# A two-layer graph network on one core: node update without idle products, destination windows turned one tile later, single homes in even tiles

### What does this kernel compute?

```python
# layer 0
flow_fwd = concat([x[dst], x[src], edge_attr], 1); dest dst
flow_bwd = concat([x[src], x[dst], edge_attr], 1); dest src
flow = relu(flow_in @ Wf1 + bf1) @ Wf2 + bf2          # 80 -> 64 -> 64
flow_total = segment_sum(flow, dest, num_segments=3125)
x = layernorm(x + relu(flow_total @ Wn1 + bn1) @ Wn2 + bn2)
# layer 1
neigh_mean = segment_sum(x[src], dst) / max(count, 1)
x = layernorm(x + relu(concat([x, neigh_mean], 1) @ W + b))
```

### What does the change do?

Three things change. The `idle_products` (28 bf16 matmuls whose result nobody reads) are taken out of the node update. Turning a stage's window (`turn_window`), adding it (`add_window`) and the waits that belong to them come one tile later, with a new wait of `sums` for the window's copy at the first tile of each later stage; the copy itself (`copy_window`) stays where it was. The 25 blocks of a stage of one home are cut into tiles of 4, 4, 4, 4, 3, 3, 3 where they were 4, 4, 4, 4, 4, 4, 1; the number of tiles stays at 234. The turn at which a stage's rows are built and loaded moves one tile back as well.

```diff
-TILES = [(s, j, min(NB, j + 4 // len(homes)) - j) for s, homes in enumerate(SUPERS) for j in range(0, NB, 4 // len(homes))]
+SIZES = {4: [1] * NB, 2: [2] * 12 + [1], 1: [4, 4, 4, 4, 3, 3, 3]}
+TILES = [(s, sum(SIZES[len(homes)][:t]), nj) for s, homes in enumerate(SUPERS) for t, nj in enumerate(SIZES[len(homes)])]
...
-            row_turn.setdefault(FIRST_OF[s] + min(tiles_here, 4) + n * max(0, tiles_here - 5) // max(1, until - first), []).append(m)
+            row_turn.setdefault(FIRST_OF[s] + min(tiles_here, 5) + n * max(0, tiles_here - 6) // max(1, until - first), []).append(m)
...
 # vector program
-        for k in range(NT + 3):
-            if k - 3 in LAST_OF:
-                add_window(LAST_OF.index(k - 3))
+        for k in range(NT + 4):
+            if k - 4 in LAST_OF:
+                add_window(LAST_OF.index(k - 4))
...
 # tensor program, pre(k)
-            if k - 2 in LAST_OF:
-                pe.wait_ge(s_wina, LAST_OF.index(k - 2) + 1)
+            if k - 3 in LAST_OF:
+                pe.wait_ge(s_wina, LAST_OF.index(k - 3) + 1)
...
 # sums(k)
             if k >= 1:
                 pe.wait_ge(s_acc, k)
+            if k == FIRST_OF[s] and s:
+                pe.wait_ge(s_winc, s)
...
 # turn_window(s)
             pe.wait_ge(s_winc, s + 1)
-            pe.wait_ge(s_Ac, min(NT, LAST_OF[s] + 2))
+            pe.wait_ge(s_Ac, min(NT, LAST_OF[s] + 3))
...
-        for k in range(NT + 3):
+        for k in range(NT + 4):
             if k < NT:
                 turn(k)
-            if k - 3 in LAST_OF:
-                turn_window(LAST_OF.index(k - 3))
+            if k - 4 in LAST_OF:
+                turn_window(LAST_OF.index(k - 4))
...
-        def idle_products(n):
-            for _ in range(n):
-                nc.tensor.matmul(bank[0][:, 0:A_WIDE[STORED]], ident_b[:, :], A_in[0][:, 0, 0:A_WIDE[STORED]], start=True, stop=True)
...
                 nc.tensor.matmul(bank[6 + q % 2][0:HID, 0:w], W21[:, :], hT[:, q % 2, 0:w], start=True, stop=True).then_inc(s_u, 1)
-                idle_products(2)
...
                 last.then_inc(s_second, 1)
-                idle_products(2)
```

### Where does the old version spend its time?

How to read it: one execution, slowest core, us unless ns; L and a number is a source line. 1 busy time by engine, 2 the same in 40 slices (tenths; PEclk the granted TensorE clock), 3 DMA queues, 4 the chain that set the end, 5 groups by cost and what they waited for, 6 DMA issues and landing times.

```text
span 1204.9 us, 44645 instructions
## 1 busy us (share of the span) xinstructions
PE 1019.6 (85%) x18373; PEld 952.3 (79%) x18381; DVE 898.6 (75%) x3294; ACT 708.5 (59%) x1300; POOL 785.2 (65%) x817
## 2 busy tenths in 40 slices
PE   4685627999977996799999999989798999888996
PEld 3573527999977996799999999989798989886554
DVE  8688877887865785588787888867788887775435
ACT  2530004776754674577777777756577777776251
POOL 2777777777777777777777777777777777600000
PEclk9655657999998997899999999989899999998598
DMA  5471102223312321222212412150222111103291
GB/s 207 148 259 25 31 17 68 76 55 78 81 39 52 85 58 34 60 73 68 66 49 48 120 46 55 38 130 16 50 41 42 38 34 30 34 11 156 96 266 18
DMA packets 148153, 87.27 MB, mean 72 GB/s; under 512 B 82811, under 2 KB 145131, under 8 KB 147560
## 3 DMA queue, kind: packets, MB, share of 16 engines
q1 hardware_dynamic: 120844, 70.54, 20.9%
q0 software_dynamic: 25792, 13.26, 4.8%
q10 hardware_dynamic: 1308, 0.55, 0.2%
HBM read 39.93 MB, written 44.33 MB: 70 GB/s over the span
## 4 chain that ended last, share of the span: by engine, by line
POOL 52%; PE 22%; issue 18%; DVE 5%; ACT 2%; DMA 1%; POOLq 0%; ACTq 0%; DVEq 0%; SPq 0%
POOL placed L585 52%; PE bank L1422 4%; PE bank L1301 3%; PE bank L1305 3%; PE bank L1303 3%; PE bank L1330 2%; PE bank L1282 1%; PE bank L1336 1%; ACT hid L686 1%; DVE hot L997 1%; PE bank L1386 1%; DVE hid L1010 1%; DVE bank L1005 1%; PE bank L1396 1%; PE bank L1375 1%
## 5 line engine op out<-in xcount | busy, mean ns | idle before, releaser
L585 POOL DMA_INDIRECT placed<-rows,places x797 | 772.7, 969 | 258.7 <-issue 242.8
L997 DVE TENSOR_SCALAR hot<-number,tile 128x128 bf16<-128x128 uint16 x1800 | 344.0, 272 | 36.2 <-DMA tile<-placed 36.2
L1301 PE MATMUL bank<-V,hotT 128*128 128x128 bf16 x2700 | 301.2, 221 | 0.0
L1303 PE MATMUL bank<-U,hotT 128*128 128x128 bf16 x2700 | 300.7, 221 | 0.0
L1305 PE MATMUL bank<-Cw,rowT 128*128 128x128 bf16 x2700 | 300.4, 221 | 0.0
L1005 DVE SCALAR_TENSOR_TENSOR bank<-bank,hid 128x512 f32<-128x512 f32 (+2 forms) x234 | 160.7, 687 | 149.6 <-ACT hid L686 145.7
L676 ACT ACTIVATE hotT<-bank 128x1024 bf16<-128x1024 bf16 (+2 forms) x234 | 230.7, 986 | 43.9 <-issue 39.7
L692 ACT ACTIVATE hid<-bank 128x512 bf16<-128x512 f32 (+2 forms) x234 | 135.9, 581 | 170.4 <-DVE bank L1005 168.9
L686 ACT ACTIVATE hid<-bank 128x512 bf16<-128x512 f32 (+2 forms) x234 | 137.4, 587 | 99.8 <-PE bank L1305 95.7
L1301 PEld LDWEIGHTS bank<-V,hotT 128*128 128x128 bf16 x2700 | 191.8, 99 | 0.7
L1303 PEld LDWEIGHTS bank<-U,hotT 128*128 128x128 bf16 x2700 | 191.1, 99 | 0.0
(11 more groups left out here) (214 smaller groups left out, 1020.5 us busy)
## 6 DMA issues: line engine op xcount, KB each, us to landing
placed<-fill SPq DMA_DIRECT2D x9, 1600.0 KB, 11.2
tile<-placed SPq DMA_DIRECT2D x220, 64.0 KB
placed<-rows,places POOLq DMA_INDIRECT x797
blocks_out<-A SPq DMA_DIRECT2D x20, 490.0 KB
A<-blocks_out SPq DMA_DIRECT2D x4, 2450.0 KB, 12.9
blocks_out<-A SPq DMA_DIRECT2D x10, 540.0 KB
A<-blocks_out SPq DMA_DIRECT2D x2, 2700.0 KB, 16.7
ea_in<-in_edge_attr_dram SPq DMA_DIRECT2D x19, 184.0 KB
```

What stands on the lines that cost most here:

```text
L585: pool.indirect_dma_start(out=placed, in_=rows[:, m % RR, c, :], in_offset=None, out_offset=bass.IndirectOffsetOnAxis(ap=index, axis=0)).t ...
L997: ins = v.tensor_scalar(hot[:, k % RH, side, c, :], number[:, at:at + P], who, None, ALU.is_equal)
L1301: nc.tensor.matmul(to, hotT[:, k % 2, c * P:(c + 1) * P], V[:, j, t, :], start=c == 0 and t == 0, stop=False)
L1303: nc.tensor.matmul(to, hotT[:, k % 2, (n + c) * P:(n + c + 1) * P], U[:, i, t, :], start=False, stop=False)
```

### How long did it take before?

| | |
|---|---|
| time, median of 3 runs | 1204.47 us (1192.04 to 1207.52) |
| profiled execution, its own time | 1206.8 us |
| profiled execution, span | 1204.9 us |
| PE busy | 1019.6 us (85%) |
| DVE busy | 898.6 us (75%) |
| ACT busy | 708.5 us (59%) |
| POOL busy | 785.2 us (65%), 797 scatters of 969 ns |
| chain that ended last | POOL 52%, PE 22%, issue 18%, DVE 5%, ACT 2%, DMA 1% |
| idle products (L1375) | 28, at 1105 to 1139 us |

### Did it help?

Run time went down by 0.61%.

The changed kernel takes 1196.55 us (median of 20 runs, 1194.4 to 1198.47), the kernel before 1207.64 us (median of 20 runs beside it, 1191.72 to 1210.64). The ratio of the two is 0.9939, with a 95% interval of 0.9913 to 0.9965. By the medians the change brings 11 us, by the ratio 7.4 us. The two differ because the times of the kernel before fall into two groups: 5 of these 20 lie at 1192 to 1197 us, the others at 1204 to 1211 us, and the changed kernel has one group only.

A forecast was written before the change was run, and what follows sets the result against it. GpSimd's scatters set the pace until about 1040 us, then TensorE's bubbles, window waits and half-clock node update counted. Savings of 1 + 4.3 - 1 + 7 = 11.3 us from 1204.5 us gave 1193 us, range 1183 to 1201 us.

The forecast's parts named there:

- 7 us for the idle products: Node update on TensorE: taking out the idle products saves 6.3 us (18 x 0.35 us) plus about 0.7 us.
- counting 20: Node update: 20 of 28 idle products count; the last eight sit beside a VectorE and ScalarE chain, only the closing pair paying.
- forecast 4.3 us: From about 1044 to 1102 us: each single home's bubble and window wait both go, twice, 4.3 us.
- 1 us of this ahead of home 34: Before about 1044 us: scatters set the pace, so TensorE's savings are worth only the slack there, about 1 us.
- two bubbles behind one-block tiles: Last single homes, until 1102 us: a bubble of 0.95 us behind each one-block tile should go, twice.
- two waits for a window's copy: Last single homes, until 1102 us: 1.21 us in which the window's turn waits for its copy should go, twice.
- a larger last tile: End of the tile pipeline: the last tile has three cells, not one, so it drains more slowly, minus 1 us.
- do not hold the clock up: Node update: TensorE runs at half clock although the idle products are there, so one takes 0.35 us.
- 11.3 us: Whole kernel: total saving, 1 + 4.3 - 1 + 7 us, from 1204.5 us.
- The strongest way to be slower: Neighbour sums: half clock for some 40 us more of products, time near 1230 us; slower by over 2%: 0.03.

### Why the time came out as forecast, and which step was wrong

**The main cause: 28 products less on TensorE's path, at half clock.** With only the idle products taken out the kernel's median fell from 1207.9 to 1201.6 us, and the node update from 36.1 to 29.1 us. Put back into the changed kernel they cost 7.6 us, and the update took 36.6 us where it took 29.6 us. With the idle products kept and only tiles and windows changed, the kernel before gained 3.7 us by the medians. The forecast had 7 us for the idle products (20 of 28 products on the path, 0.35 us each); the two pairs of profiles in which only they differ show 7.1 and 7.0 us, and the profiles before and after the change 6.5 us. The forecast's working (18 x 0.35 us and about 0.7 us for the first two, at nearly full clock) does not quite give that: the first two took 0.38 us together in the profile of before, which makes 6.7 us. The reason for counting 20 was right too: at the end of the update a chain of VectorE and ScalarE (layer norm, then the last `uT`) sets the pace, and TensorE's wait for it grew from 0.58 to 2.04 us once the products were gone.

**From the last scatter to the node update: 4.5 us, forecast 4.3 us, with two misses that cancel.** This stretch took 54.5 us and takes 50.1 us. The forecast put 1 us of this ahead of home 34, then two bubbles behind one-block tiles (0.95 us each) and two waits for a window's copy (1.21 us each), less 1 us for a larger last tile. The first of the two bubbles is home 33's and ends at 1050.50 us, ahead of home 34's first adjacency product at 1053.79 us. Cut at that product, the forecast is 1.95 us ahead of it and 2.4 us behind it; measured are 1.2 us and 3.2 us.

Behind the cut the larger last tile cost less than was forecast. From the start of home 34 to that of home 35 it took 24.8 us and takes 22.8 us; from there to the node update 25.6 and 24.4 us. The one bubble and the two waits that are gone make 3.37 us, the gain is 3.22 us, so the last tile gave back about 0.15 us and not 1 us: with three cells the idle time ahead of its sums fell from 1.28 to 0.60 us.

Ahead of the cut two things were not in the forecast. The same waits were taken away at every earlier stage, and nearly all of that was lost, as forecast: TensorE's waits for the copy fell by 18 us, and VectorE's waits for tiles rose by 13 us, from 36.2 to 49.4 us. But with even tiles and the later turn only ahead of home 34, 2.8 us were left at the start of the update: 0.95 us of home 33's bubble, 1.5 us by which home 34's one-hots started earlier against the scatters, and 0.3 us more. The forecast read VectorE's wait of 0.53 us for home 34's tile as the place where the scatters set the time. In the kernel before that tile landed 3.44 us after its load was issued, by a single late part; the others had landed after 1.9 us. With the idle products alone taken out it took 3.63 us, again by one late part; in the changed kernel, with the idle products put back into it and with only its early stages changed, all of the load had landed after 1.9 us. In both traces with the late part a 16 KB packet of instructions, 1.4 us long, ran while the load was under way, and in the three others none did. That the packet delayed the part is inferred from this and not tested, and whether the change or the execution moved it is open.

The changed kernel kept only 1.2 of these 2.8 us, and the clock accounts for the difference. TensorE stood idle for 3.56 us at home 34, and its granted clock was 0.50 for about 3.4 us after that; home 34's first adjacency product came 2.9 us behind the last scatter. With the early stages alone changed TensorE was idle for 1.87 us there, the clock stayed at 1.00, and that product came 1.3 us behind the last scatter. Half clock over 3.4 us costs 1.7 us of work, close to the 1.6 us between the two. Each of these figures is of one execution. A pause of 5.0 us put into GpSimd ahead of home 34's scatters cost 3.5 us of kernel time, and VectorE's wait there rose from 4.4 to 6.9 us, which confirms that the scatters set the time there in the changed kernel. That the sum for this stretch fits within 0.2 us is luck: its terms were off by 0.7 to 0.9 us, in opposite directions.

**The wrong step: that the idle products "do not hold the clock up".** The forecast took one profile, in which the granted clock was 0.50 in the node update with the idle products there, and concluded that they do nothing. That profile was one of a kind that makes up about three quarters. Over 62 runs of the kernel before, 17 took 1189 to 1197 us, the others 1204 to 1211 us; where the granted clock was recorded (42 runs) it was 0.910 to 0.920 in the 12 quick ones and 0.898 to 0.906 in the rest. The changed kernel had no quick run in 20, and its clock never rose above 0.901. With six idle products in each place instead of two, all 10 runs had a clock of 0.911 to 0.918, and the profile shows 1.00 throughout the node update: such products can hold the clock. The size of the quick group fits an update at full clock. With four idle products to a chunk and full clock a chunk would take 4.55 - 8 x 0.18 = 3.1 us against 5.85 us, so five chunks save, by this estimate, some 14 us, the distance of the two groups. The mean granted clock of the quick runs is higher by 0.013 to 0.016 of 1205 us, 16 to 19 us, and 36 us at 0.50 in place of 1.00 make 18 us. No profile of a quick run of the kernel before was taken, so that its update ran at full clock is inferred from its clock and its time, not shown.

What ended the quick runs is open. With the idle products taken out of the kernel before, one run of 12 was still quick (1191.6 us, clock 0.915), where 17 of 62 were with them; with them put back into the changed kernel, one of 12 was (1189.4 us, clock 0.910), where none of 20 was without them. So the quick runs fell from 27% to 8% with either half of the change alone, and 12 runs each do not tell the two halves apart. That two idle products in each place made the quick runs is therefore likely at most, by the result with six.

TensorE was busy without a gap in the update at half clock (10.00 of 10 us from 1110 us on) as at full clock (5.00 of 5 us with six idle products in each place), so busy time alone does not tell which clock is granted. The Trainium skill (TensorE: Matmul & The Clock Gate, What's actually happening) says that "the default state is throttled, and activity releases the throttle". By that rule, the traces agree for the dense bf16 products behind the update (0.50 to 0.99 within about 2 us, at 1129 us) and for the 3.56 us of idleness at home 34 (down to 0.50); in the update TensorE was as fully busy at 0.50, with float32 products of 65 rows and four wide bf16 products to a chunk, as at 1.00, with twelve of them.

**This is why the measured gain is 7.4 us and not 11.3 us.** The 11.3 us were reckoned from a profile at half clock. Against the three quarters of the runs of before that look like it the change gains 11 us, just what was forecast; against the other quarter it loses 3 to 4 us. Weighted, 0.73 x 11 - 0.27 x 3.5 = 7.1 us. The changed kernel has an even time and no quick runs.

**The strongest way to be slower did not come.** The fear was that without the idle products the clock would rise late, with the neighbour sums at half clock and a time near 1230 us. The clock rose about 2 to 3 us into the neighbour products, as before. The stage behind was 1.2 us longer in the profile (65.7 and 64.6 us): its one dip of the clock, at a stretch of short products with gaps of 0.24 us, lasted 6.8 us of half clock in all (0.52 at 1155 to 1160 us) and the one of before 3.4 us (0.74 at 1165 to 1170 us). That does not come with the change: all eight profiles have this dip. It lasts 6.8 us in three of them, among them the kernel before with six idle products in each place, and about 3.4 us in the other five, among them the changed kernel with a pause of GpSimd.

### What carries over to other kernels?

A saving on an engine ahead of a point where another one releases the work is worth only the slack at that point: look for the last such point before the end, and take the slack from a load's issue and landing beside other loads of its kind (here 3.44 us against 1.9 us), because a short wait may be for one late part. The idleness that a saving leaves there can cost clock behind it (here 3.56 us of idleness, then 3.4 us at half clock). When work that nobody reads is there to hold a clock, one profile can't say whether it does: look at the granted clock of every run, and change its dose before judging it. Here either end was better than the middle by the medians: none (1201.6 against 1207.9 us) and six in each place (1201.2 against 1205.4 us), where two had been. Two groups in the times of a kernel are a finding, and a change that removes one of them moves the median and the mean differently.

### What did the runs show of the hardware?

TensorE's granted clock can stay at 0.50 through 20 us in which it is never idle, when the products are float32 on 65 rows with few bf16 products between them. Six 432-column bf16 products in place of two kept it at 1.00 in that stretch and made the kernel 4 us quicker by the medians (1201.2 and 1205.4 us), although 56 products were added; by the ratio over all runs it was no quicker (0.9999). A single idleness of 3.56 us in dense bf16 work was followed by about 3.4 us at half clock; one of 1.87 us in the same place (early stages only changed) was not, nor one of 0.77 us (idle products put back).

A load of 64 KB whose other parts landed 1.9 us after its issue had one part that landed after 3.44 us, and VectorE waited for that one.
